# The first exponentials in two column parts, and the low-rank rows loaded without zeros and split by ScalarE and GpSimd

### Which function is being tuned?

```python
# _wkv, per channel over time, k = layernorm(x), v = ctx_2048, w = -exp(time_decay), u = time_first
#   (aa, bb: decayed sums of exp(k) * v and of exp(k); the maxima pp only keep the numbers small)
y_t = (e1 * aa + e2 * vt) / (e1 * bb + e2)
# feed-forward
w_up = dequant4bit(w_up_q, w_up_scale).T            # (q - 7.5) * scale, blocks of 64
y1 = x1 @ w_up + b_up + x1 @ w_up_lora_a @ w_up_lora_b
x2 = jax.nn.relu(y1)
w_down = dequant4bit(w_down_q, w_down_scale).T
y2 = x2 @ w_down + b_down + x2 @ w_down_lora_a @ w_down_lora_b
# whole
x = x + wkv(layernorm(x), ctx_2048)
x = x + ffn(layernorm(x))
```

### Which lines change?

The exponentials of the first two token tiles are made in two column parts each: columns 0 to 127 of both tiles first, counted by a semaphore of their own (`e_first`) that the first `turn_e` waits for, then columns 128 to 511, the second tile's remainder after the first scaled copy. The host no longer pads the low-rank rows: 48 rows are loaded for each slot, in two loads, after GpSimd has cleared all of `rows_raw` (96 partitions x 1024). ScalarE makes the rounded copies of both slots, and GpSimd makes the two low parts, one ahead of the first column split, one after the first residual; VectorE makes none. TensorE waits for the second low part only before the first down weight.

```diff
@@ sync
             for j in FIRST:
                 load_mix(0, j)
-            sp.dma_start(rows_raw, lora_rows).then_inc(lora_in, 16)
+            sp.wait_ge(rows_zero, 1)
+            for w in range(2):
+                sp.dma_start(rows_raw[w * 3 * RANK:(w + 1) * 3 * RANK, w, :], lora_rows[w]).then_inc(lora_in, 16)
             load_v(0, FIRST, 0)
@@ gpsimd
             def cols_low_first():
-                pool.wait_ge(ln1_done, 2)
                 pool.wait_ge(cols_hi, 1)
...
+            def rows_lo(w):
+                pool.wait_ge(rows_hi, w + 1)
+                low = rows[w * DN:w * DN + RANK, w, :]
+                nc.gpsimd.tensor_tensor(low, rows_raw[w * DN:w * DN + RANK, w, :], low.bitcast(F32),
+                                        ALU.subtract).then_inc(rows_done, 1)
...
+            pool.wait_ge(id_done, 1)
+            nc.gpsimd.memset(rows_raw, 0.0).then_inc(rows_zero, 1)
+            pool.wait_ge(rows_zero, 1)
             pool.wait_ge(par_in, 16)
...
             ln1(1, SECOND)
+            pool.wait_ge(ln1_done, 2)
+            rows_lo(0)
+            pool.wait_ge(rows_done, 1)
             cols_low_first()
             pool.wait_ge(cols_first, 1)
             weight_scale(0)
             weight_scale(1)
             wkv(0, FIRST, 0)
             residual(0, FIRST, 0)
+            pool.wait_ge(res_done, 1)
+            rows_lo(1)
+            pool.wait_ge(rows_done, 2)
             weight_scale(2)
@@ scalar
+            def exp_part(j, cols, done):
+                nc.scalar.activation(mix[:, j, cols], mix[:, j, cols], ACT.Exp, bias=shift1[:, j:j + 1],
+                                     scale=rstd1[:, j:j + 1]).then_inc(done, 1)
+            def rows_split(w):
+                nc.scalar.activation(rows[:, w, :], rows_raw[:, w, :], ACT.Copy).then_inc(rows_hi, 1)
...
+            act.wait_ge(lora_in, 32)
+            rows_split(0)
+            rows_split(1)
             act.wait_ge(ln1_done, 1)
-            exp_k(0)
-            exp_k(1)
+            for j in FIRST:
+                exp_part(j, slice(0, P), e_first)
+            exp_part(0, slice(P, D), e_done)
             act.wait_ge(alpha_done, 1)
             exp_scaled(0, FIRST, 0)
+            exp_part(1, slice(P, D), e_done)
             cols_split(0)
             kv_scaled(0, FIRST, 0)
@@ vector
-            def split_rows():
-                dve.wait_ge(lora_in, 16)
-                for w in range(2):
-                    nc.vector.tensor_copy(rows[:, w, :], rows_raw[:, w, :]).then_inc(rows_hi, 1)
-                for w, a in ((0, 0), (1, DN)):
-                    dve.wait_ge(rows_hi, w + 1)
-                    low = rows[a:a + RANK, w, :]
-                    nc.vector.tensor_tensor(low, rows_raw[a:a + RANK, w, :], low.bitcast(F32),
-                                            ALU.subtract).then_inc(rows_done, 1)
...
             stats1(0, FIRST, [mix[:, j, :] for j in FIRST], FIRST)
-            split_rows()
             stats1(1, SECOND, [mix[:, j, :] for j in SECOND], SECOND)
@@ tensor
+            pe.wait_ge(e_first, len(FIRST))
+            turn_e(FIRST, 0)
             pe.wait_ge(e_done, len(FIRST))
-            turn_e(FIRST, 0)
             turn_e(FIRST, 1)
             pe.wait_ge(ref_done, 2)
             turn_e(FIRST, 2)
-            pe.wait_ge(rows_done, 2)
+            pe.wait_ge(rows_done, 1)
             weights(0)
...
             weights(1)
             turn_x1_first(1)
+            pe.wait_ge(rows_done, 2)
             weights(2)
@@ host
-    none = np.zeros((3 * RANK, D), np.float32)
-    rows = np.stack([np.concatenate([a_up.T] * 3 + [none]), np.concatenate([none] + [b_dn_l] * 3)], axis=1)
+    rows = np.stack([np.concatenate([a_up.T] * 3), np.concatenate([b_dn_l] * 3)])
```

More of the change, by code:

```diff
@@ L312, in build @@
         beta_done = sem("beta_done")
+        rows_zero = sem("rows_zero")
         rows_hi = sem("rows_hi")
@@ L335, in build @@
         zp_done = sem("zp_done")
+        e_first = sem("e_first")
         e_done = sem("e_done")
```

### What did one profiled run look like?

How to read it: one execution, slowest core, us unless ns; L and a number is a source line. 1 busy time by engine, 2 the same in 40 slices (tenths; PEclk the granted TensorE clock), 3 DMA queues, 4 the chain that set the end, 5 groups by cost and what they waited for, 6 DMA issues and landing times.

```text
span 787.7 us, 10870 instructions
## 1 busy us (share of the span) xinstructions
PE 761.8 (97%) x3708; PEld 633.4 (80%) x3708; DVE 541.3 (69%) x740; ACT 332.8 (42%) x591; POOL 318.6 (40%) x289
## 2 busy tenths in 40 slices
PE   2799999999999999999999999999999999999998
PEld 2698999988888888888888888888888888888886
DVE  7899899699847995588845997478936998430001
ACT  5786854444244324343344433343243433422221
POOL 6597555264322642255321733235411642212121
PEclk9999999999999999999999999999999999999999
DMA  8455410243005200143005210053003200010001
GB/s 262 142 184 176 133 58 1 81 140 102 0 1 187 91 16 1 50 137 107 0 0 165 75 53 0 1 185 107 0 0 127 86 0 0 0 54 0 1 1 54
DMA packets 34462, 54.68 MB, mean 69 GB/s; under 512 B 7968, under 2 KB 10016, under 8 KB 34432
## 3 DMA queue, kind: packets, MB, share of 16 engines
q1 hardware_dynamic: 34288, 54.32, 21.7%
q10 hardware_dynamic: 144, 0.00, 0.0%
HBM read 45.89 MB, written 8.42 MB: 69 GB/s over the span
## 4 chain that ended last, share of the span: by engine, by line
PE 86%; DVE 8%; ACT 3%; issue 2%; DMA 1%; POOL 0%; DVEq 0%; SPq 0%; ACTq 0%
PE y L1557 14%; PE acc L1574 14%; PE acc L1573 14%; PE acc L1572 14%; PE y L1556 14%; PE y L1554 14%; DVE past L1089 2%; DVE den L1172 1%; PE acc L1496 1%; DVE st L1078 1%; DVE den L1165 1%; DMA wq_up<-in_q_up 1%; DVE den L1124 0%; DVE kv L1103 0%; DVE mix L1188 0%
## 5 line engine op out<-in xcount | busy, mean ns | idle before, releaser
L622 POOL TENSOR_TENSOR h_lo<-relu,h_hi 128x512 fp32r<-128x512 f32 (+1 forms) x137 | 176.3, 1288 | 369.1 <-ACT relu L858 351.6
L852 ACT ACTIVATE h_hi<-y,bias_up 128x512 fp32r<-128x512 f32 (+1 forms) x144 | 92.1, 640 | 323.9 <-PE y L1557 322.4
L1557 PE MATMUL y<-n_hi,up_lo 128*128 128x512 f32 (+1 forms) x576 | 215.0, 373 | 0.0
L1554 PE MATMUL y<-n_hi,up_hi 128*128 128x512 f32 (+1 forms) x576 | 212.8, 369 | 1.0 <-ACT relu L858 1.0
L1556 PE MATMUL y<-n_lo,up_hi 128*128 128x512 f32 (+1 forms) x576 | 213.3, 370 | 0.0
L1574 PE MATMUL acc<-h_lo,dn_hi 128*128 128x512 f32 (+1 forms) x576 | 213.3, 370 | 0.0
L1573 PE MATMUL acc<-h_hi,dn_lo 128*128 128x512 f32 (+1 forms) x576 | 212.7, 369 | 0.0
L1572 PE MATMUL acc<-h_hi,dn_hi 128*128 128x512 f32 (+1 forms) x576 | 212.2, 368 | 0.0
L1554 PEld LDWEIGHTS y<-n_hi,up_hi 128*128 128x128 f32 x576 | 108.9, 189 | 21.5 <-ACT relu L858 1.2
L1556 PEld LDWEIGHTS y<-n_lo,up_hi 128*128 128x128 f32 x576 | 108.6, 189 | 21.7
L1573 PEld LDWEIGHTS acc<-h_hi,dn_lo 128*128 128x128 f32 x576 | 108.2, 188 | 21.0
(11 more groups left out here) (158 smaller groups left out, 732.1 us busy)
## 6 DMA issues: line engine op xcount, KB each, us to landing
vin<-in_ctx_t SPq DMA_DIRECT2D x28, 256.0 KB, 4.9
mix<-in_x_t SPq DMA_DIRECT2D x24, 256.0 KB, 3.4
x_odd<-in_x_t SPq DMA_DIRECT2D x16, 256.0 KB, 3.3
out<-x_even SPq DMA_DIRECT2D x16, 256.0 KB, 5.7
out<-x_odd SPq DMA_DIRECT2D x16, 256.0 KB, 5.4
wq_up<-in_q_up SPq DMA_DIRECT2D x12, 256.0 KB, 4.0
wq_dn<-in_q_dn SPq DMA_DIRECT2D x12, 256.0 KB, 3.7
bc<-scratch SPq DMA_DIRECT2D x6, 512.0 KB, 4.5
```

The lines of the kernel that those rows point to most:

```text
L622: nc.gpsimd.tensor_tensor(h_lo[s][:, part], relu[:, relu_columns(js, i)], h_hi[s][:, part].bitcast(F32), ALU.subtract).then_inc(hlo_done, 1)
L852: nc.scalar.activation(h_hi[s][:, part], y1[i % 2][:, cols], ACT.Relu, bias=bias_up[:, i:i + 1]).then_inc(hhi_done, 1)
L1554: nc.tensor.matmul(y1[i % 2][:, cols], up_hi[:, k, cut], n_hi[:, k, cols], start=(k == 0), stop=False)
L1557: last = nc.tensor.matmul(y1[i % 2][:, cols], up_lo[:, k, cut], n_hi[:, k, cols], start=False, stop=(k == KT - 1))
```

### How fast was the old version?

| | before |
|---|---|
| median of 3 runs | 790.13 us (789.9 to 791.34) |
| the profiled execution | 789.78 us, span 787.7 us |
| PE busy | 761.8 us (97% of the span) |
| DVE busy | 541.3 us (69%) |
| ACT busy | 332.8 us (42%) |
| POOL busy | 318.6 us (40%) |
| granted TensorE clock | 1.00 |
| PE busy in 0 to 10 us | 1.06 us |
| PE busy in 10 to 25 us | 7.06 us |
| PE busy in 32 to 60 us | 26.44 us of 28 |

### What was expected?

TensorE was taken as the bound from about 32 us, after a start of waits across engines. Gains of 0.9 less 0.3 less 0.0 to 0.2, put at 0.4 to 0.8 us, gave 789.5 us, range 788.5 to 790.5.

### What happened to the run time?

Run time stayed within half a per cent, up by 0.20%.

| | before | changed |
|---|---|---|
| median of 20 runs each | 789.84 us (789.13 to 791.34) | 791.66 us (790.29 to 793.24) |
| ratio, 95% interval | | 1.0020 (1.0014 to 1.0026) |
| the profiled execution, its span | 789.78, 787.7 us | 791.39, 789.2 us |

The change makes the kernel slower by 0.2%, 1.8 us. The forecast was 789.5 us, with a range up to 790.5.

What follows compares the result with a forecast made beforehand.

Steps and rivals of the forecast that it cites:

- what the two low parts cost on GpSimd: GpSimd's two subtractions of about 1.3 us each, between weight scales with about 0.9 us of slack, cost 0.1 to 0.3 us.
- The head start from the column parts: First block's transposes wait for two 128x128 exponentials, about 0.3 us each, in place of 1.52 us: 0.9 us off.
- taking the split from VectorE gains nothing: VectorE loses its row split of 0.79 and 1.42 us, which filled a wait before its product at 10.18: no gain.
- the forecast's seed: Chain step at 11.87 us, after the kva scan at 11.75; both were to come only 0.5 to 0.8 us earlier.
- ScalarE's second remainder: Second exponential remainder, 0.6 us, ahead of ScalarE's low-rank copy (0.62) and scaled kv (0.48); limits scan and seed gains.
- whether the rows would land in time: Clearing delays the load queue about 1 us; rows, now 192 KB, land near 5.5, ScalarE's copies end by about 7.
- The sum: Total gain over the start: 0.9 less 0.3 less 0.0 to 0.2, given as 0.4 to 0.8 us.
- the clock is full throughout: Claim for the whole kernel that the clock is full; no size given.
- the start shifts the end at most one to one: From about 32 us TensorE is the bound, so gains at the start move the end at most one to one.
- The strongest way to slower: Rows land after 7 us, copies delay exponentials, GpSimd's subtractions hold up first weights: 1.8 us more, 791.9 us; slower 0.07.

### Why was the prediction wrong?

The change splits the first exponentials in column parts, loads the low-rank rows without their zeros after a clearing, and gives their copies to ScalarE and their low parts to GpSimd. It was forecast to gain 0.4 to 0.8 us; it lost 1.8 us (ratio 1.0020, 1.0014 to 1.0026).

- **The main cause.** The two low parts on GpSimd, 1.26 us each, made its in-order queue the chain of the start. With only these two instructions returned to VectorE the changed kernel took 789.43 us instead of 791.66 (ratio to the kernel before 0.9993, 0.9984 to 1.0002); with them left on GpSimd but placed in its idle time ahead of the second half's root it took 789.76 us (1.0001, 0.9992 to 1.0010). So it is the place in the queue that costs, not the work.
- **The step that failed: what the two low parts cost on GpSimd.** The forecast gave GpSimd 0.9 us of slack between the weight scales and charged 0.1 to 0.3 us (0.0 to 0.2 in its sum). The slack was real, but it was 0.83 us of idle time ahead of the first scale and 0.69 ahead of the third, each set against an insertion of 1.33 us (1.26 and the gap of its completion). The first scale began 0.97 us later: 0.39 from the later root, 1.33 from the low part, less the wait of 0.83, which gives 0.89 of it. The third began 1.79 us later: 0.97 already there, 1.34 more, 0.19 for a residual that took 0.91 instead of 0.72, less the wait of 0.69, which gives 1.81. The right reckoning was to walk the queue with each insertion and take the waits off as they were used up, once.
- **What was not followed at all: who stands behind a weight scale.** Behind the third scale GpSimd adds the second residual, for which TensorE waits ahead of the third weight (22.27 us instead of 20.47); TensorE feeds ScalarE's high part (24.27 us instead of 22.48), and behind this, in ScalarE's own order, stand the exponentials of the second half (25.29 instead of 23.49), which need none of it. TensorE's transposes of them, the fourth weight and ScalarE's normalization behind it follow. Of 1.8 us the first up product kept 1.21, as in the kernel before TensorE stood waiting for VectorE at this place (until 25.21 us), which took up the rest.
- **The head start from the column parts was put too high.** The forecast took 0.3 us for a 128x128 exponential, from another instruction of that shape, and 0.9 us off. The first two took 0.88 us together instead of 1.52, and the parts brought the transposes 0.64 us forward. That they came 1.09 us earlier, more than forecast, is luck: 0.45 came from a term that was put at nothing, in the next point.
- **That taking the split from VectorE gains nothing was only partly right.** The forecast saw that it filled a wait. But in the kernel before GpSimd's last instruction of the first root began while VectorE subtracted, and took 0.54 us instead of 0.20, so the exponentials began at 7.28 us instead of 6.83. And VectorE's statistics of the second half began at 7.97 us right behind the split, without a wait. In the changed kernel with the low parts put back on VectorE they lie in a wait (5.97 to 7.39 us, with the next load landing at about 7.9), so there the move took work from an engine that was waiting and gave it to one that was not.
- **The head start was then mostly lost at VectorE.** Its scan of the scaled products, and the logarithm of the denominator with which ScalarE begins the division (the forecast's seed), came 0.26 us earlier (11.49 and 11.61 us), where 0.5 to 0.8 were expected. The forecast laid the shortening on ScalarE's second remainder. What set it was VectorE: it must first finish the statistics of the second half, and their loads were issued at 3.86 us instead of 2.58, behind a clearing of 0.95 us. The forecast looked only at whether the rows would land in time (they did, at 5.39 us, and ScalarE's copies ended by 6.54, in its idle time, as forecast), not at the next loads in the same queue. With the late issue undone and GpSimd's low parts kept, VectorE's first product came at 9.23 us instead of 10.18, but the kernel still took 791.43. With the rows padded in one early load and the low parts on VectorE it took 789.76 us, ratio 0.9997 (0.9988 to 1.0005), so even without the rest the parts of the exponentials, with ScalarE's copies, give at most 0.1%.
- **The sum does not follow from its terms.** 0.9 less 0.3 less 0.0 to 0.2 is 0.4 to 0.6 us, not 0.4 to 0.8. This changes nothing in the outcome.
- **That the clock is full throughout holds only for the granted clock**, 1.00 in every stretch. By the pace of its products TensorE ran at the lower of its two levels, 1.2 GHz, up to 33.7 us before and to about 36 us after the change, which makes 0.6 of the 1.8 us at the first hidden activation in these two traces.
- **That the start shifts the end at most one to one was right for this change.** Every hidden activation from 122 us on is 1.53 to 1.55 us later in the changed kernel's trace, against 1.80 for the first one. It isn't strict: with the low parts back on VectorE the first one was 0.35 us later than before the change and those from 122 us on 0.46.
- **The strongest way to slower named half of the mechanism.** It had GpSimd's subtractions holding up the first weights, and 791.9 us, close to what was measured; but it tied this to row loads landing after 7 us, which didn't happen (5.39 us) and wasn't needed. That its number lies so near is partly luck.

What GpSimd's instructions cost was not the error: 16x512 elements took 1.26 us, the same as 32x512, against 0.71 us on VectorE (1.42 for two). The Trainium skill, page "GPSIMD Engine Reference", section "Elementwise — side-by-side cycle accounting", states about 2.6 cycles an element for this operation on GpSimd and about 1 on VectorE; 512 elements would take 1.11 us by it at the 1.2 GHz that the page's "Specifications" give, ahead of dispatch, as an estimate. The trace agrees, with 1.26 us. A 128x512 weight scale, whose second operand is a broadcast scale, took 1.04 us, a little less.

Open: in the kernel before, with nothing else changed, the same two low parts on GpSimd cost 0.8 us (ratio 1.0007, 0.9999 to 1.0016), less than the 2 us that they cost in the changed kernel. Whether the later loads or the new order on ScalarE make them dearer there was not told apart. In the kernel before, taking them from VectorE also lets the first exponentials begin 0.4 us earlier (6.87 us in its trace), which may offset a part; no run tests it. Open too is why the changed kernel with its rows padded in one load took 791.43 us, when its trace has the third weight scale 0.9 us earlier than the changed kernel's.

### What carries over to other kernels?

Before work is moved to a less busy engine, walk that engine's program in order through the stage in question: list its idle times, take each insertion off them one after the other, and follow what every later instruction of the queue releases, on other engines' queues too. A busy share of 40% said nothing here; before the change the queue waited only 2.4 us, in three pieces, between 9.7 and 22.9 us, while in the changed kernel a free 2.4 us lay just ahead of them. Look also at what the engine that gives the work away had been slowing down. And when a transfer is made to wait, look at what is issued behind it on the same queue before looking at its own landing.

### What did the runs show of the hardware?

In the three places where a GpSimd instruction began while VectorE made a low part, it was stretched. The last instruction of the first root, on 128x2 elements, took 0.54 us in the kernel before (begun at 6.71 us, VectorE's first low part running from 6.51 to 7.18) and 0.66 us with only the second low part on VectorE (6.63, against 6.56 to 7.24), and 0.20 us in the other six traces, where it began beside no such instruction. In the kernel with both low parts on VectorE the power for the decay, begun at 6.81 us beside the second of them, took 1.45 us instead of 1.00 or 1.01 in the other seven traces.

TensorE's pace rises at a time that hardly follows the kernel. The profile gives the granted clock as 1.00 in every stretch of both traces, yet 256-column products follow each other every 0.21 us at first, which is the pace of 1.2 GHz, and every 0.12 us later, near that of 2.4 GHz. Before the change the rise came at about 33.7 us, 2.0 us after the first up product; in the changed kernel it came only during the weight transposes after 35.4 us. Two lines of the kernel before, then the changed kernel:

```profile
33.32 0.41 PE L1556 MATMUL y<-n_lo,up_hi 128*128 128x256 f32 x1
...
33.88 0.28 PE L1556 MATMUL y<-n_lo,up_hi 128*128 128x256 f32 x1
```

```profile
34.95 0.41 PE L1573 MATMUL y<-n_hi,up_hi 128*128 128x256 f32 x1
...
35.17 0.41 PE L1575 MATMUL y<-n_lo,up_hi 128*128 128x256 f32 x1
...
35.38 0.41 PE L1576 MATMUL y<-n_hi,up_lo 128*128 128x256 f32 x1
...
37.30 0.28 PE L1573 MATMUL y<-n_hi,up_hi 128*128 128x256 f32 x1
...
37.42 0.28 PE L1575 MATMUL y<-n_lo,up_hi 128*128 128x256 f32 x1
```

This, and not GpSimd's queue, makes the shift grow from 1.21 us at the first up product to 1.80 at the first hidden activation. What TensorE had done before differs little: after 28.0 us (before) or 29.2 us (changed) it was idle for 2.0 us, and then busy without a gap. In the kernel with the low parts back on VectorE the first up product began at 31.15 us, earlier than in the kernel before, and the pace still rose only at about 35.1 us, which cost it 0.9 us against the kernel before in that one execution; with the parts and ScalarE's copies alone it began at 31.85 us, and the pace rose at 33.3 us. The Trainium skill, page "TensorE: Matmul & The Clock Gate", section "Part 1: The HAM clock gate", says that the array runs at 1.2 GHz until activity releases it and that the moment of the release varies from run to run. The traces agree in that it came between 33.3 and about 36.6 us in the eight kernels; no run here repeats a trace of one kernel, so its spread within one kernel wasn't seen.

Landings vary too. With the same loads issued in the same order, the padded rows reached VectorE at 5.80 us in the kernel before and at 7.85 us in the execution profiled with GpSimd's low parts alone. In the two other traces with this load, issued at 1.65 us, they arrived at 5.68 and 6.68 us; the two smaller loads issued at 2.55 us arrived between 5.22 and 5.39 us in all four traces that have them. Single executions of the kernel before lie between 788.87 and 791.34 us, so a single trace settles the order of the waits, and only the medians settle a difference of a microsecond.
